# A graph network's second pass: ten tiles of a group through the dense path instead of five

## The diff under test

One chunk of five tiles moves from the sparse path to the dense one: `SC` becomes 3, so `ST` is 15 and `DT` is 10. Every loop and tile sized by them follows, the additions of `add_sums` too (3 + 10 instead of 4 + 5). GpSimd waits, ahead of a group's second and third chunk, until the chunk before has landed. The one-hots and the builds are cut into three runs (0 to 4, 4 to 7, 7 to 10), set between the counts.

```diff
-SC = 4
+SC = 3
 ST = SC * CT
 DT = GT - ST
...
                     if behind:
                         pool.wait_ge(gat[c], g * (16 * CT))
                         pool.nop(nofuse=True)
+                    if c:
+                        pool.wait_ge(gat[c - 1], (g + 1) * 16 * CT)
+                        pool.nop(nofuse=True)
                     for t in range(c * CT, (c + 1) * CT):
                         pool.indirect_dma_start(rows[:, slot, t, :], None, d["y1"], bass.IndirectOffsetOnAxis(
                             ap=sd[:, slot, t, 0:1], axis=0)).then_inc(gat[c], 16)
...
-                    one_hots(0, 3)
+                    one_hots(0, 4)
                     blocks(0)
                     blocks(1)
-                    one_hots(3, DT)
+                    one_hots(4, 7)
                     counts(0)
                     blocks(2)
+                    one_hots(7, 10)
                     counts(1)
                     add_sums(w)
                     blocks(3)
...
-                    build(0, 3)
+                    build(0, 4)
                     before_chunk(0)
-                    build(3, DT)
+                    build(4, 7)
                     behind_chunk(0)
                     before_chunk(1)
+                    build(7, DT)
                     behind_chunk(1)
                     before_chunk(2)
                     pe.wait_ge(taken, w * DT + DT + 2)
```

## The computation

```python
ci = rsqrt(max(out_deg, 1)); cj = rsqrt(max(in_deg, 1))
msg = features[src] * ci[src][:, None]
agg = segment_sum(msg, dst, num_segments=n) * cj[:, None]
h = where(in_deg[:, None] > 0, agg, features)
out = relu(h @ W.T + b)
```

## Where the time went without the edit

| | before |
|---|---|
| time, median of 3 (range) | 17764.18 us (17758.17 to 17775.5) |
| profiled execution, time and span | 17775.5 us, 17773.2 us |
| GpSimd busy | 11674.2 us, 66% |
| TensorE matmul / weight load busy | 11670.9 us, 66% / 9761.6 us, 55% |
| VectorE busy | 8421.0 us, 47% |
| ScalarE busy | 3470.2 us, 20% |
| pass 1, gathers' first and last start | 4783.0 and 7951.8 us |
| 6000 to 6500 us, GpSimd / PE / VectorE / ScalarE busy | 379.2 / 360.9 / 316.1 / 62.7 us |

### One profiled run, no edit

How to read it: one execution, slowest core, us unless ns; L and a number is a source line. 1 busy time by engine, 2 the same in 40 slices (tenths; PEclk the granted TensorE clock), 3 DMA queues, 4 the chain that set the end, 5 groups by cost and what they waited for, 6 DMA issues and landing times. The chain is left out here.

```text
span 17773.2 us, 284363 instructions
## 1 busy us (share of the span) xinstructions
PE 11670.9 (66%) x64194; PEld 9761.6 (55%) x64195; DVE 8421.0 (47%) x17778; ACT 3470.2 (20%) x9773; POOL 11674.2 (66%) x12025
## 2 busy tenths in 40 slices
PE   6777777777677777776776666666654455565655
PEld 6666666666655555554555555555633245555555
DVE  3666666666676666662112444444422234344444
ACT  1111011011111111114443111111132223333331
POOL 4666666666677777766666666666356666666663
PEclk9999999999955555555555555555555555555555
DMA  4333333333222122123333222222233323222221
GB/s 121 89 88 89 89 89 89 89 89 90 70 53 54 52 54 54 52 50 108 111 109 98 78 78 78 78 78 78 52 93 89 89 84 83 82 81 82 82 81 49
DMA packets 1599140, 1422.62 MB, mean 80 GB/s; under 512 B 997004, under 2 KB 1465903, under 8 KB 1594658
## 3 DMA queue, kind: packets, MB, share of 16 engines
q1 hardware_dynamic: 601532, 637.00, 13.7%
q0 software_dynamic: 430000, 478.20, 10.9%
q10 hardware_dynamic: 567508, 306.27, 6.2%
HBM read 1000.17 MB, written 420.17 MB: 80 GB/s over the span
## 5 line engine op out<-in xcount | busy, mean ns | idle before, releaser
L1762 POOL DMA_INDIRECT order<-l_msg,l_uring x6250 | 6076.0, 972 | 3085.9 <-issue 1721.9
L551 POOL DMA_INDIRECT l_rows<-btab,l_sd x3125 | 3011.3, 964 | 1650.4 <-issue 1047.3
L1911 PEld LDWEIGHTS ps<-l_ordb,l_ohs 128*128 128x128 f32 x15040 | 3263.6, 331 | 313.8 <-issue 313.8
L1911 PE MATMUL ps<-l_ordb,l_ohs 128*128 128x49 f32 x15040 | 3385.2, 415 | 0.0
L1090 POOL DMA_INDIRECT l_rows<-y,l_sd x2500 | 2397.7, 959 | 782.8 <-issue 761.9
L1909 PE MATMUL ps<-l_none 1*128 1x490 bf16 x752 | 437.9, 582 | 2389.6 <-DVE l_ohs L1794 1183.9
L692 PE MATMUL ps<-l_rhs,l_lhs 64*128 x6250 | 1421.9, 423 | 789.9 <-DVE l_rows L628 480.9
L692 PEld LDWEIGHTS ps<-l_rhs,l_lhs 64*128 64x128 f32 x6250 | 1350.8, 328 | 851.3 <-issue 851.3
L1909 PEld LDWEIGHTS ps<-l_none 1*128 1x128 bf16 x752 | 74.0, 98 | 2479.5 <-issue 1270.5
L707 PEld LDWEIGHTS ps<-l_ohe,l_hid 128*128 128x128 f32 x6250 | 1343.0, 332 | 38.0 <-ACT l_hid L737 20.4
L707 PE MATMUL ps<-l_ohe,l_hid 128*128 128x32 f32 x6250 | 1360.3, 401 | 3.7 <-ACT l_hid L737 3.7
(11 more groups left out here) (317 smaller groups left out, 15189.2 us busy)
## 6 DMA issues: line engine op xcount, KB each, us to landing
l_ordb<-order SPq DMA_DIRECT2D x752, 250.0 KB
l_dstb<-ids SPq DMA_DIRECT2D x250, 600.0 KB
order<-l_msg,l_uring POOLq DMA_INDIRECT x6250
order<-l_zero ACTq DMA_DIRECT2D x125, 775.0 KB
l_eat<-in_ea40P SPq DMA_DIRECT2D x625, 120.0 KB, 2.1
gates<-l_made ACTq DMA_DIRECT2D x625, 120.0 KB
l_gin<-gates SPq DMA_DIRECT2D x125, 600.0 KB
l_rows<-btab,l_sd POOLq DMA_INDIRECT x3125
```

Source lines behind the costliest of these rows:

```text
L551: pool.indirect_dma_start(rows[:, t, :], None, d["btab"], bass.IndirectOffsetOnAxis(ap=sd[:, t, 0:1], axis=0)).then_inc(gat[c], 16)
L1762: pool.indirect_dma_start(d["order"], bass.IndirectOffsetOnAxis(ap=uring[:, t:t + 1], axis=0), msg[:, t, :], None).then_inc(sc[c], 16)
L1911: done = t.matmul(red[b % 2][:, ds(slots[k], MW)], ohs[b][:, k, :], ordb[b][:, k, 0:MW], start=False, stop=False, skip_group_check=True)
```

## Expected

GpSimd bounds pass 1 before, the TensorE and VectorE chain after: 23.7 + 2.2 + 1.1 + 0.2 + 0.3 - 0.9 = 26.6 us against 25.2, 1.4 us x 125 = 180 us more. Predicted 17,950 us, range 17,820 to 18,130 us.

## On the chip

The kernel now needs 1.6% more time.

| | before | after |
|---|---|---|
| time, median of 4 (range) | 17767.67 us (17758.17 to 17775.5) | 18061.18 us (18046.67 to 18073.42) |
| ratio, 95% interval | | 1.0165 (1.0147 to 1.0182) |
| profiled execution | 17775.5 us | 18105.4 us |
| first to last window of pass 1 (start of `inside`) | 3110.3 us | 3411.0 us |
| windows of pass 1 | 125 | 126 |

The kernel became 293 us slower. A window is counted here from one start of VectorE's `inside` to the next. Pass 1 alone grew by 300.7 us in the two traces; the profiled executions differ by 30 us more, ahead of and behind the pass, while the medians differ by only 293 us, so nothing is built on these 30.

A forecast was written before the change was run, and what follows sets the result against it.

The forecast's parts named there:

- That GpSimd stops being the limit, and its new waits are free: Pass 1: GpSimd's 15 gathers and two waits of 1.5 to 2.5 us take 22 to 24 us, no longer setting the end.
- The chain of the kernel before, 23.7 us: Pass 1 before the change: TensorE and VectorE without the 1.5 us wait for gathered rows take 23.7 us a group.
- The additions, 1.1 us: Between one-hots and multiply: 13 additions take 3.67 us where 9 took 2.54, 1.1 us more a group.
- The products with 60 columns, nearly unchanged: The multiply's 98 products stay near 89 ns each with 60 columns in place of 30, 0.2 us in all.
- The five tiles' one-hots, 2.2 us: VectorE in pass 1: five more tiles need one-hots at 0.44 us each, adding 2.2 us a group.
- The shorter gathered product, -0.9 us: TensorE's gathered product falls from 40 matmuls to 30, 0.9 us less a group on TensorE alone.
- The loaded registers, 0.3 us: VectorE in pass 1 loads five more registers, adding 0.3 us a group.
- One price for all 125 groups: Pass 1: every group costs 1.4 us more, times 125, 180 us in all.
- The likeliest way to a faster kernel: Five tiles fit wholly into VectorE's waits, only additions count, chain 23.9 us, time 17,600 us; chance of faster 0.12.

## Review

### Why the prediction was right in kind and short in size

**What caused the slower time.** The chain of VectorE and TensorE now sets the pace of the pass, and the change made it 3.2 us a window longer: 18,061 us instead of 17,768. The change takes a quarter of the work from GpSimd, which was the limit by a small margin only, and puts other work on this chain, which ran just behind it. With 16 instead of 20 gathers the kernel before took 24.17 us a window on average (2997.3 / 124) against 25.08: 0.9 us could be gained. The changed kernel takes (3411.0 - 22.4) / 124 = 27.33 us, without one extra window of 22.4 us. The chain thus grew by 3.16 us. Where it grew is read from VectorE's instructions, as averages of the windows behind the first 40 groups (3.05 us there), between the kernel before with 16 gathers and the changed kernel:

| stretch of a window | chain before | changed | |
|---|---|---|---|
| `inside` to the first addition (one-hots, first two counts) | 6.6 us | 8.3 us | +1.7 |
| the additions | 2.5 us | 3.6 us | +1.1 |
| to the reduction into `rank` | 6.2 us | 6.0 us | -0.1 |
| to the next `inside` (with the load of registers) | 8.7 us | 9.2 us | +0.4 |

Two parts were taken out of the changed kernel one at a time: without four of the thirteen additions the pass took 1.40 us a window less, and without one-hots, builds and copies of five of the ten dense tiles 1.25 us less. Both stand on the path, then. The longer load of registers and some 0.4 us of the first stretch, which stayed in the second of these runs, were read from the traces and not taken out by themselves.

**That GpSimd stops being the limit, and its new waits are free: right.** The prediction put the waits at 1.5 to 2.5 us each and off the path. Without them the changed kernel took 18077.74 us, 1.0161 times the kernel before, against 1.0165 with them. The same wait put alone into the kernel before, where GpSimd sets the pace, stands there three times a group, with 2.2 us idle each time, and made it 720 us slower. The Trainium skill, "DMA: Bandwidth & Descriptors", section "Anatomy of one DMA — SWDGE (gpsimd) path", puts the fixed cost of such a transfer at about 2.0 us, most of it the confirmation that the last byte has landed. The trace agrees, with 2.2 us from the end of a chunk's last issue to the next issue.

**The chain of the kernel before, 23.7 us: right.** It was worked out as the group's 25.2 us less TensorE's 1.5 us of waiting for rows. With GpSimd out of the way the windows took 23.81 us behind the first 40 groups; in these it was 24.54.

**The additions, 1.1 us: right.** Thirteen took 3.67 us as forecast. Leaving four of them out gave back 1.40 us a window, 174 us in all: 1.15 are their own length, and for the other 0.25 no cause is shown.

**The products with 60 columns, nearly unchanged: right.** Where the clock was mostly 1.2 GHz twenty took 1.81 us against 1.78, about 90 ns each, whether 30 or 60 columns stream, and their weight loads were busy for 1.68 us of that. The Trainium skill, "TensorE: Matmul & The Clock Gate", section "LDWEIGHTS (loading the stationary operand)", puts the time of a weight load at its columns divided by 1.2, in ns, which makes 80 ns for 96 columns, an estimate by that page. The measured spacing is 10 ns over that and does not move with the columns of the moving operand, which fits a loop paced by its weight loads. At 2.4 GHz the page's figure does not hold here: 38 products and their loads took 1.86 us, 49 ns each.

```profile
6225.54 1.68 PEld L1341 LDWEIGHTS ps<-l_adj,yhm 128*96 128x96 f16 x20 [3.09 <-DVE acc L1167]
...
6231.83 1.86 PE L1341 MATMUL ps<-l_adj,yhm 128*96 128x60 f16 x38
```

**The five tiles' one-hots, 2.2 us: too large by about 0.5.** The prediction added VectorE's full 5 x 0.44 us. It argued that VectorE's wait for the first count came from the late rows and would vanish with them, and so it did. It left out the wait for the second count, 0.61 us in the window shown of the kernel before. With GpSimd out of the way VectorE still waited 0.57 us there, and that wait took up part of the new work: from `inside` to the first addition the window grew by 1.7 us. Nor is this VectorE's work alone. Leaving out five tiles' one-hots gave back 64 us (0.5 us a window); leaving out their builds and copies as well gave 151 us. In the first of these runs VectorE waited 0.87 us for the second count: the builds and copies alternate over two PSUM buffers and hold it almost as late as VectorE does.

**The shorter gathered product, -0.9 us: wrong.** It had been booked as a gain of the whole chain, in the same breath as the remark that VectorE's side doesn't gain it. It gained nothing. TensorE ends its group, then waits for VectorE's first one-hot, 3.43 us in one window of the changed kernel, and that starts only when VectorE is through its own group. It was so before the change too: with 16 gathers a group TensorE waited 2.32 us at this place, so a shorter product could only have made it wait longer. This error of 0.9 us and the 0.5 above go opposite ways. That the window behind the first 40 groups, forecast at 26.6 us, came out as near as 26.98 is in part luck.

**The loaded registers, 0.3 us: too small, 0.5.** VectorE's idle time before `inside` went from 2.2 to 2.72 us behind the first 40 groups and from 1.69 to 2.18 us in them.

**One price for all 125 groups: wrong, and the largest part of the shortfall.** The first 40 groups hold two more VectorE instructions of 0.75 us each. The kernel before took 24.77 us there on average, 0.3 us over the chain alone, so the change cost 27.89 - 24.77 = 3.12 us in each of these and 27.06 - 25.23 = 1.83 us in the others. The prediction used 1.4 us for all, 180 us in sum. Measured over the 124 windows between the first start and the last, 40 x 3.12 + 84 x 1.83 = 278 us.

**The second window: not foreseen.** With ten dense tiles instead of five one group of 125 needed a second window, 22.4 us. 278 + 22 = 300 us, against 300.7 in the traces and 293 in the medians.

The likeliest way to a faster kernel was that the five tiles would fit wholly into VectorE's waits. A part of them did, about 0.5 of 2.2 us. The whole would not have been enough: the additions alone (1.1 us) use up the 0.9 us between 24.17 and 25.08 that were to be gained, and the shorter gathered product, which this way counted on too, gave nothing.

### What to carry to other kernels

When a round of the limiting engine takes only one or two microseconds longer than the next chain, moving work from one to the other can gain at most that lead; measure it by starving the limiting engine of some of its work, before anything is moved. Price what is added in each stretch that has its own work per round, not with one round's numbers for all, and book a saving only on the engine that is waited for. In this kernel a wait cost its length on the engine that sets the pace and nothing measurable off it: the same wait was worth 720 us in the kernel before and none in the changed one.

### What the hardware showed that was not expected

The granted clock rose with the change, though TensorE is less busy. Busy time by stretch (PE, PEld, DVE, ACT, POOL), granted clock, DMA share and GB/s, 6500 to 7000 us, of the kernel before:

```profile
6500.00:7000.00 500.00, 365.96 (x3159) 270.00 (x3159) 316.30 (x1012) 60.06 (x96) 379.21 (x397) 0.55 0.20 53
```

of the kernel after:

```profile
6500.00:7000.00 500.00, 334.72 (x2944) 224.19 (x2942) 341.29 (x1194) 112.05 (x180) 267.39 (x275) 0.66 0.18 44
```

and of the changed kernel with only five tiles built:

```profile
6500.00:7000.00 500.00, 346.66 (x2849) 239.29 (x2847) 319.82 (x1069) 61.34 (x99) 279.01 (x291) 0.51 0.18 46
```

and of the changed kernel with one-hots for five tiles but all ten built:

```profile
6500.00:7000.00 500.00, 328.37 (x3012) 217.32 (x3012) 313.36 (x1036) 117.29 (x190) 273.00 (x285) 0.69 0.18 46
```

The mean clock was 0.55 and 0.51 of full speed with five tiles built, 0.66 and 0.69 with ten. That the builds raise it is not shown by themselves, since the kernels with ten also have products of 60 columns. It is mostly 1.2 GHz (0.50), with stretches at 2.4 GHz (1.00). In the window of the changed kernel shown above there are two: one begins during the last builds, with TensorE busy for 1.70 of 2 us shortly before, and one during the multiply, with TensorE busy for 2.00 of 2 us:

```profile
6218.00:6220.00 2.00, 1.70 (x7) 0.56 (x7) 2.00 (x8) 1.71 (x3) 1.40 (x2) 0.50 0.12 18
6222.00:6224.00 2.00, 0.83 (x4) 0.32 (x4) 1.10 (x7) 1.18 (x2) 0.62 (x1) 1.00 0.01 2
6228.00:6230.00 2.00, 2.00 (x22) 1.72 (x21) 0.67 (x1) 0.00 (x0) 1.07 (x2) 0.50 0.09 12
6232.00:6236.00 4.00, 3.15 (x68) 3.00 (x66) 3.43 (x7) 0.00 (x0) 3.08 (x4) 1.00 0.12 17
```

The twenty products that start at 6230.48 us, across the second rise, took 1.31 us, where they take 1.78 at 1.2 GHz. The faster products bring little, since TensorE only waits the longer for VectorE's next one-hots. What the clock itself is worth in this pass was not measured alone; it may be part of the 0.25 us that four additions gave back beyond their own length.
